# A graph layer and a mixture of experts: the down weights kept raw on chip and split block by block on ScalarE and VectorE

## What was changed

`w_first` is gone. All eight experts' down weights are loaded raw into `dn_raw` at the start of part B, behind the first three blocks' rows in the same queue. In each block ScalarE copies the expert's down weights to the high half and VectorE subtracts, into one of two buffers; ScalarE waits for all eight transfers ahead of block 0's copy. TensorE waits for `dnlo_ready` in each block and reads the buffer at a fixed address; its registers, and the eight blocks peeled from its loop, are gone. GpSimd only issues the adds. Two writes of fixed spare rows move from the end of part A into its loop, at step 3.

```diff
-        w_first = keep("w_first", [P, WC])
...
-            sp.dma_start(w_first[:], experts[:, 0, WC:2 * WC]).then_inc(w_first_loaded, 16)
...
                 if isinstance(i, int) and i == 3:
 
+                    sp.wait_ge(S["a_const"], 1)
+                    sp.dma_start(regions[E * REG:E * REG + BT, :].rearrange("(t p) d -> p t d", p=P), zero_rows[:]).then_inc(S["padded"], 16)
+                    sp.dma_start(out[T:T + BT, :].rearrange("(t p) d -> p t d", p=P), zero_rows[:, :, 0:D]).then_inc(S["padded"], 16)
                     sp.wait_ge(S["s_split"], 3)
...
-                    sp.dma_start(regions[E * REG:E * REG + BT, :].rearrange("(t p) d -> p t d", p=P), zero_rows[:]).then_inc(S["padded"], 16)
-                    sp.dma_start(out[T:T + BT, :].rearrange("(t p) d -> p t d", p=P), zero_rows[:, :, 0:D]).then_inc(S["padded"], 16)
...
-        w_hi = sb("w_hi", [P, E * WC], F32R)
-        w_lo = sb("w_lo", [P, E * WC], F32R)
+        dn_hi = sb("dn_hi", [P, 2, WC], F32R)
+        dn_lo = sb("dn_lo", [P, 2, WC], F32R)
+        dn_raw = sb("dn_raw", [P, E * WC])
...
-            for e in range(1, E):
-                sp.dma_start(w_lo[:, e * WC:(e + 1) * WC].bitcast(F32), experts[:, e, WC:2 * WC]).then_inc(S["w2_loaded"][e], 16)
+            for e in range(E):
+                sp.dma_start(dn_raw[:, e * WC:(e + 1) * WC], experts[:, e, WC:2 * WC]).then_inc(S["w2_loaded"][e], 16)
...
-            def split_down(e):
...
-                pool.tensor_copy(w_hi[:, c], src).then_inc(S["w2_hi"], 1)
-                pool.wait_ge(S["w2_hi"], e + 1)
-                pool.tensor_tensor(w_lo[:, c], src, w_hi[:, c].bitcast(F32), ALU.subtract).then_inc(S["w_split"], 1)
...
+            def split_down(j, par):
+                base = act.value_load(tile_exp[0:1, bass.ds(j, 1)], min_val=0, max_val=(E - 1) * WC)
+
+                wait_if(act, S["y_ready"], (j - 1) * BP)
+                if isinstance(j, int) and j == 0:
+                    for e in range(E):
+                        act.wait_ge(S["w2_loaded"][e], 16)
+                act.copy(dn_hi[:, par], dn_raw[:, bass.ds(base, WC)]).then_inc(S["dnhi_ready"], 1)
...
                 if inside(j, NB):
                     split_hidden(j, par, 1)
+                    split_down(j, par)
                 if inside(j + 2, NB):
                     split_up(j + 2, par)
...
+            def split_down(j, par):
+                base = dve.value_load(tile_exp[0:1, bass.ds(j, 1)], min_val=0, max_val=(E - 1) * WC)
+                dve.wait_ge(S["dnhi_ready"], j + 1)
+                dve.tensor_tensor(dn_lo[:, par], dn_raw[:, bass.ds(base, WC)], dn_hi[:, par].bitcast(F32),
+                                  ALU.subtract).then_inc(S["dnlo_ready"], 1)
...
+                if inside(j, NB):
+                    split_down(j, par)
                 if inside(j + 2, NB):
                     split_up(j + 2, par)
...
                     pe.wait_ge(S["hlo_ready"], j * 2)
-                    if waiting:
-                        pe.wait_ge(S["w_split"], pe.value_load(tile_num[0:1, bass.ds(j - 1, 1)], min_val=1, max_val=E))
+                    pe.wait_ge(S["dnlo_ready"], j)
...
-                            for lhs, rhs in ((hT_hi, w_hi), (hT_lo, w_hi), (hT_hi, w_lo)):
+                            for lhs, rhs in ((hT_hi, dn_hi), (hT_lo, dn_hi), (hT_hi, dn_lo)):
                                 last = pe.matmul(ps_Y[:, t, 0:D], lhs[:, 1 - par, k, t * P:(t + 1) * P],
-                                                 rhs[:, bass.ds(base + k * D, D)], start=(n == 0), stop=(n == 3 * KH - 1))
+                                                 rhs[:, 1 - par, k * D:(k + 1) * D], start=(n == 0), stop=(n == 3 * KH - 1))
```

More of the change, by code:

```diff
@@ L98, in gat_moe @@
         up_loaded = [sem(f"up_loaded_{n}") for n in range(E)]
-        w_first_loaded = sem("w_first_loaded")
         ident = keep("ident", [P, P])
@@ L119, in part_a @@
     add_after = v["add_after"]
-    experts, shared, s_raw, s_loaded, up_raw, up_loaded, w_first, w_first_loaded = (
-        v[k] for k in ("experts", "shared", "s_raw", "s_loaded", "up_raw", "up_loaded", "w_first", "w_first_loaded"))
+    experts, shared, s_raw, s_loaded, up_raw, up_loaded = (
+        v[k] for k in ("experts", "shared", "s_raw", "s_loaded", "up_raw", "up_loaded"))
     H, KH, out, regions, x2, stored = (v[k] for k in ("H", "KH", "out", "regions", "x2", "stored"))
@@ L1163, in part_b @@
     ident, tile_row, tile_exp, tile_num, regions, out = (v[k] for k in ("ident", "tile_row", "tile_exp", "tile_num", "regions", "out"))
-    REG, DX, w_first, w_first_loaded, up_raw, up_loaded, add_after, ADD_INC, stored, NG = (
-        v[k] for k in ("REG", "DX", "w_first", "w_first_loaded", "up_raw", "up_loaded", "add_after", "ADD_INC", "stored", "NG"))
+    REG, DX, up_raw, up_loaded, add_after, ADD_INC, stored, NG = (
+        v[k] for k in ("REG", "DX", "up_raw", "up_loaded", "add_after", "ADD_INC", "stored", "NG"))
     BP = BT // P
@@ L1189, in part_b @@
         names = ("xT_ready xhi_ready xlo_ready uphi_ready uplo_ready h_ready silu_ready "
-                 "hhi_ready hlo_ready y_ready y_scaled issued pool_held dve_held w2_hi w_split")
+                 "hhi_ready hlo_ready y_ready y_scaled issued pool_held dve_held dnhi_ready dnlo_ready")
         S = {n: sem("b_" + n) for n in names.split()}
@@ L1197, in part_b, with steps @@
         LOOPS = (NB - 7) // 8
-        def steps(eng, body, by_weights=False):
+        def steps(eng, body):
             for j in range(-1, 4):
[L1202 to L1208, removed]
+                body(j, j % 8)
+            with eng.Fori(0, LOOPS) as n:
                 for u in range(8):
@@ L1235, in _ @@
         def _(pool):
-            def split_down(e):
[L1237 to L1243, removed]
-                pool.tensor_copy(w_hi[:, c], src).then_inc(S["w2_hi"], 1)
-                pool.wait_ge(S["w2_hi"], e + 1)
-                pool.tensor_tensor(w_lo[:, c], src, w_hi[:, c].bitcast(F32), ALU.subtract).then_inc(S["w_split"], 1)
             def body(j, slot):
-                if isinstance(j, int) and 0 <= j + 2 < E - 2:
-                    split_down(j + 2)
                 if not inside(j - 1, NB):
@@ L1269, in body @@
                 hold(pool, S["issued"])
-            split_down(0)
             for par in range(2):
                 pool.wait_ge(stored[par], through(NG - 2 + par, par, 16))
[L1274 to L1282, removed]
+            steps(pool, body)
             for par in range(2):
@@ L1375, in _, with body @@
         def _(pe):
[L1377 to L1382, removed]
+            def body(j, slot):
                 par = slot % 2
-                if inside(j - 1, NB):
-                    base = start(slot - 1)
                 if inside(j, NB):
@@ L1417, in body @@
                         for k in range(KH):
-                            for lhs, rhs in ((hT_hi, w_hi), (hT_lo, w_hi), (hT_hi, w_lo)):
+                            for lhs, rhs in ((hT_hi, dn_hi), (hT_lo, dn_hi), (hT_hi, dn_lo)):
                                 last = pe.matmul(ps_Y[:, t, 0:D], lhs[:, 1 - par, k, t * P:(t + 1) * P],
-                                                 rhs[:, bass.ds(base + k * D, D)], start=(n == 0), stop=(n == 3 * KH - 1))
+                                                 rhs[:, 1 - par, k * D:(k + 1) * D], start=(n == 0), stop=(n == 3 * KH - 1))
                                 n += 1
                         last.then_inc(S["y_ready"], 1)
-                if inside(j + 1, NB):
-                    pe.reg_load(start_of[(slot + 1) % 4], tile_exp[0:1, bass.ds(j + 1, 1)])
-            steps(pe, body, True)
+            steps(pe, body)
 def kernel(**inputs):
```

## What the kernel has to compute

```python
def _L0_ffn_ref(x, gate_w, w1, w2, sg_gate, sg_up, sg_down):
    # 8192 rows of 256; E = 8 experts, H = 512 hidden, TOP_K = 2
    logits = xf @ gate_w.T * SCALE
    topk_w, idx = jax.lax.top_k(logits, TOP_K)
    topk_w = jax.nn.softmax(topk_w, axis=-1)
    comb = jnp.zeros((n, E), dtype=xf.dtype).at[jnp.arange(n)[:, None], idx].add(topk_w)
    h = jax.nn.silu(jnp.einsum('td,ehd->teh', xf, w1))
    eo = jnp.einsum('teh,edh->ted', h, w2)
    routed = jnp.einsum('te,ted->td', comb, eo)
    shared = jax.nn.silu(xf @ sg_gate.T) * (xf @ sg_up.T) @ sg_down.T
    return (routed + shared).reshape(b, s_len, d)
x = x + _L0_gnn_ref(_layernorm(x, axis=-1), adj, L0_gnn_W, L0_gnn_a)
x = x + _L0_ffn_ref(_layernorm(x, axis=-1), L0_ffn_gate_w, L0_ffn_w1, ...)
```

## The kernel as it stood

| | |
|---|---|
| profiled execution, its own time | 959.24 us |
| its span | 957.5 us |
| TensorE busy | 880.5 us (92%) |
| VectorE busy | 662.4 us (69%) |
| ScalarE busy | 501.1 us (52%) |
| GpSimd busy | 473.0 us (49%) |
| last work of part A, first transposes of part B | about 495.7 us, 500.96 us |
| seven transfers of down weights (512 KB each) issued | 501.48 to 504.97 us |
| 700 to 800 us: TensorE, VectorE, ScalarE, GpSimd busy | 100.0, 66.1, 61.9, 51.6 us |
| last down multiplications of the trace start | 939.12 us |

### Its profile

The page is one execution under the profiler, slowest core; times in us unless marked ns, Lnnn a source line. Parts: engine busy times, 40 slices in busy tenths (PEclk is TensorE's granted clock), DMA queues, the critical chain, the costliest instruction groups (busy, mean ns, idle before and its releaser), DMA issues. The chain is left out here.

```text
span 957.5 us, 21145 instructions
## 1 busy us (share of the span) xinstructions
PE 880.5 (92%) x6224; PEld 810.9 (85%) x6225; DVE 662.4 (69%) x1473; ACT 501.1 (52%) x830; POOL 473.0 (49%) x441
## 2 busy tenths in 40 slices
PE   5579999998999999999968999999999999999993
PEld 3468888887888888887858999999999999999993
DVE  5676778876678877776567966666666666666661
ACT  1444545554545554454425666666666666666651
POOL 3215444445444445444446976555555555555554
PEclk9779999999999999999998999999999999999997
DMA  8122732332332331112276366555555555554543
GB/s 290 62 77 68 281 102 90 107 118 74 99 102 87 105 96 58 56 68 70 90 206 216 50 114 106 88 84 87 85 88 89 89 89 89 89 89 84 92 55 37
DMA packets 79334, 96.39 MB, mean 101 GB/s; under 512 B 15280, under 2 KB 70832, under 8 KB 79152
## 3 DMA queue, kind: packets, MB, share of 16 engines
q1 hardware_dynamic: 52688, 59.74, 21.4%
q0 software_dynamic: 26592, 36.00, 20.6%
HBM read 48.63 MB, written 47.07 MB: 100 GB/s over the span
## 5 line engine op out<-in xcount | busy, mean ns | idle before, releaser
L1266 POOL DMA_INDIRECT out_rows<-y_sb,rows x142 | 226.1, 1592 | 191.7 <-DVE y_sb L1369 143.3
L394 POOL DMA_INDIRECT regions<-xn,scatter_row x128 | 129.7, 1013 | 87.9 <-DVEq L45 43.9
L1300 ACT ACTIVATE hid<-ps_H 128x512 f32<-128x512 f32 x142 | 84.9, 598 | 166.4 <-PE ps_H L1397 164.3
L1337 DVE TENSOR_TENSOR hT_lo<-hid,hT_hi 128x512 fp32r<-128x512 f32 x142 | 109.5, 771 | 83.2 <-ACT hT_hi L1307 83.0
L1419 PE MATMUL ps_Y<-w_hi,hT_hi 128*128 x568 | 165.2, 291 | 0.9 <-DVE y_sb L1369 0.8
L1397 PE MATMUL ps_H<-xT_hi,up_hi 128*128 128x256 f32 x568 | 160.2, 282 | 4.2 <-DVE xT_lo L1354 4.2
L1397 PE MATMUL ps_H<-xT_hi,up_lo 128*128 128x256 f32 x568 | 159.7, 281 | 0.0
L1419 PE MATMUL ps_Y<-w_lo,hT_hi 128*128 x568 | 159.4, 281 | 0.0
L1419 PE MATMUL ps_Y<-w_hi,hT_lo 128*128 x568 | 159.4, 281 | 0.0
L1397 PE MATMUL ps_H<-xT_lo,up_hi 128*128 128x256 f32 x568 | 159.4, 281 | 0.0
L1397 PEld LDWEIGHTS ps_H<-xT_hi,up_hi 128*128 128x128 f32 x568 | 107.7, 190 | 5.1 <-DVE xT_lo L1354 5.1
(11 more groups left out here) (193 smaller groups left out, 2035.0 us busy)
## 6 DMA issues: line engine op xcount, KB each, us to landing
rows<-regions SPq DMA_DIRECT2D x71, 265.0 KB
xT_sb<-in_x_cols SPq DMA_DIRECT2D x16, 512.0 KB
x_sb<-in_x SPq DMA_DIRECT2D x16, 512.0 KB
out_rows<-x SPq DMA_DIRECT2D x16, 512.0 KB
up_raw<-in_experts SPq DMA_DIRECT2D x8, 512.0 KB, 8.4
w_lo<-in_experts SPq DMA_DIRECT2D x7, 512.0 KB, 6.8
regions<-zero_rows SPq DMA_DIRECT2D x9, 265.0 KB
out_rows<-y_sb,rows POOLq DMA_INDIRECT x142, 3.9
```

The costliest lines, as they stand in the source:

```text
L394: pool.indirect_dma_start(out=regions, out_offset=bass.IndirectOffsetOnAxis(ap=scatter_row[:, par, c:c + 1], axis=0), in_=xn2[:, slot, c % ...
L1266: pool.indirect_dma_start(out=out, out_offset=bass.IndirectOffsetOnAxis(ap=rows[:, slot, t, D + E:DX].bitcast(U32), axis=0), in_=y_sb[:, s ...
L1300: act.activation(hid[:, ks], ps_H[:, ks], ACT.Silu).then_inc(S["silu_ready"], 1)
L1337: dve.tensor_tensor(hT_lo[:, par, ks], hid[:, ks], hT_hi[:, par, ks].bitcast(F32), ALU.subtract).then_inc(S["hlo_ready"], 1)
```

## Timing with the edit

The edit cost 0.59% of the run time.

The kernel took 960.32 us (958.83 to 962.78) against 955.41 us: slower, by a ratio of 1.0059 with an interval of 1.0035 to 1.0082. The profiled execution after took 962.69 us, with a span of 960.5 us; that of before took 959.24 us with a span of 957.5 us, which is above all five timed runs beside it (953.6 to 956.74). The traces therefore show 3.0 us of difference where the medians show 4.9.

The account below looks back on a forecast made before the run. TensorE, never idle in steady state, was taken to set the pace. Steady state 0, start +1.3, stall given back 0.6, last block about +1.3 and spare rows 0 summed to +2.0 us: 957.4 us, range 954 to 962.

Parts of the forecast that it names:

- Steady state: Second part, every block: the added ScalarE copy and VectorE subtract fit in the slack beside TensorE, 0 us.
- The wait at the start: Block 0 of the second part: ScalarE waits for all eight transfers, block 2's up multiplication starts later, +1.3 us.
- strongest way to a slowdown: Block 0: TensorE waits 3 us or more and its clock falls, 3.6 us more, 961 us in all.
- A later stall of 0.6 us given back by GpSimd: Second part: GpSimd's splits no longer stretch VectorE's operations, which gives back a later stall of 0.6 us.
- The last block: End of the second part: the last down split has no up multiplication to hide behind, about +1.3 us.
- The spare rows: End of the first part: their two writes leave a stretch where the last store comes later anyway, 0 us.

Follow-up runs that it names:

- the early wait: The kernel after, but ScalarE waits at block 0 for expert 0's down weights alone, for the other seven at block 3: 956.5 us, ratio 1.001 to the kernel before.
- the block 67 edit: The kernel after, but in block 68's step VectorE scales block 67's result ahead of the down and up splits: 958.01 us, ratio 1.0031 to the kernel before.

## Looking back

### Why the prediction was right in its direction and short in its size

The change cost time at two places, both outside the steady state, and the prediction named both; it made the first too small and got the second by another route than the true one. The forecast was 957.4 us, 2.0 more than before; 960.32 was measured, inside the range of 954 to 962 and on the side of "slower by over 0.3%", which had been given 0.36; the case held likeliest, within 0.3% of the kernel before (0.57), did not come.

**The main cause: ScalarE waits at block 0 for all eight experts' down weights, where only expert 0's are needed.** The eighth 512 KB transfer landed at 515.6 us, and TensorE, which had its other work for the block done at about 513.4, sat 4.9 us. With the wait cut to expert 0 the way from the end of part A to block 2 took 21.9 us instead of 29.2 (24.2 in the kernel before), and the kernel 956.5 us instead of 960.3. Of these 7.3 us, 4.95 are the later start of the first down multiplication and 2.35 its longer run at the lower clock. With the scaling of block 67 also moved ahead of the splits it took 953.94 us, a ratio of 0.9981 (0.9964 to 0.9997) to the kernel before. So the loss is in those two places. That the extra work in each block costs nothing is what the traces say, in which TensorE does not wait once between block 2 and the last down multiplication; the medians are less sharp, as both places were then shorter than in the kernel before (21.5 against 24.2 us, 23.4 against 24.3) and the kernel only 0.9 us faster.

**Steady state, forecast at 0 us: right.** VectorE's busy time in 100 us rose from 66.1 to 84.6 us, ScalarE's from 61.9 to 78.3, and TensorE did not wait once. The scaling of a result came 1.14 us later in the block, as the added subtract of 1.23 us should make it, and that fitted into the slack. The prediction gave a block 5.83 us; the trace of the kernel before has 6.09 us between the first up multiplications of most blocks. No term of the sum used this figure.

**The wait at the start, forecast at +1.3 us: mis-sized, it is +5.0 us.** Three more traces that keep this wait have +4.1 to +4.3 us. The prediction put the landing at 515.2, the first down multiplication at 517.5 and the up multiplication of block 2, with VectorE's input for it, at 520.5; the trace has 515.6 and 518.34, VectorE's input at 520.63, and the up multiplication only at 523.60. The first three look close, but part A ended 0.6 us earlier in this trace: counted from there, the first down multiplication began after 24.0 us and not 22.5, 1.4 us more than forecast. The larger part is the step behind. The sum left 3.0 us for the down multiplication, and it took 5.26 us, because the clock had fallen to 0.50 in TensorE's idle time: 2.3 us more. The prediction told of this fall as its strongest way to a slowdown and priced it at 3.6 us, but left it out of the sum. Its own times left TensorE idle for 2.8 us (514.74 to 517.5), and it took some 3 us of idle time to be what had brought the clock down before. At the end of part A the clock fell 4.2 us behind TensorE's last matmul in the kernel before (0.80 in the window of 498 to 500 us, the matmul ended at 495.0) and 2.7 us behind it in the kernel after (0.76 in the window of 496 to 498 us, ended at 494.3), so an idle time of 2.8 us was no ground to leave the fall out; the measured one was 4.9 us. With 30 unused matmuls in the idle time the clock stayed at 1.00 and the same down multiplication took 2.74 us. Where the fall came, it took 4.24 to 5.26 us, so the clock cost 1.3 to 2.5 us from one trace to another.

One term was not in the sum and worked the other way. In the kernel before, the up multiplication of block 2, which the forecast counts from, was itself late: it waited 1.37 us for VectorE, whose operations GpSimd's splits had stretched. Without these splits and with the wait cut, the stretch is 2.3 us shorter than in the kernel before. So 24.2 us less 2.3, plus 4.95 of wait, plus 2.35 of clock make the 29.2.

**A later stall of 0.6 us given back by GpSimd: right, 0.84 us.** The one stretch of transposes at 546.5 us, with the wait behind it, took 1.19 us before; in the kernel after each such stretch from there on takes 0.35, so 0.84 us came back.

**The last block, forecast at +1.3 us: near in size, wrong in its reason.** The prediction said that the last block's down split, with no up multiplication to hide behind, holds back the last down multiplication. It does hold it back (1.5 us of wait), and this costs nothing: its result was scaled at 945.2 us, and its add was issued at 952.06. The end is set by the adds of the last blocks, each waiting for those before to land. That chain starts with block 67's add, which waits for VectorE's scaling, and the down split ahead of the scaling pushes it back. The end took 26.2 us from block 70's up multiplication instead of 24.3 (25.7 to 26.9 in the other traces with this order). Of the 1.9 us, 1.1 are the later start of block 67's add against that up multiplication (2.95 us ahead of it instead of 4.07); 0.6 are longer links from there to block 70's first add, where one issue took 2.46 us, and 0.2 lie behind it. With block 67 scaled ahead of the splits it took 23.3 us, and the wait of 1.5 us was still there; that is more than was lost, as the scaling then also ran ahead of the up split. The same 1.14 us that the steady state swallows are thus paid once, where a chain hangs on the scaling.

**The spare rows, forecast at 0 us: the trace agrees.** Put back, they left TensorE's wait for the first rows at 5.8 us (6.1 in the kernel after), since the last store of part A is issued 5.3 us behind them. The times alone, 961.72 and 960.32 us, could not show a difference of this size.

**What the sum missed and no run settles: the pace in the middle.** Between block 2 and block 70 the kernel before took 414.0 us (413.2 without its stall), the kernel after 410.7. It would be tempting to credit the fixed addresses of the down weights. But TensorE's program is the same in the kernel after, in the one with the early wait, in the one with block 67 scaled first, in the one with both and in the one with the spare rows put back, and these took 410.7, 413.1, 411.1, 411.1 and 412.8 us. With a register address added it took 412.8 us, with unused matmuls added 410.8. An up multiplication of 24 matmuls takes 2.83 us or 2.73 us; in the quicker traces 18 to 22 of the 68 are of the short kind, in the slower ones 8 to 10. What picks the one or the other stays open. It is worth 2.4 us in a trace. The early wait saved 7.3 us in its stretch and 5.0 us in the span of its trace, and this 2.4 us is the larger part of the difference. It does not explain why the medians differ by only 3.8 us: put on top of the block 67 edit, the early wait saved 6.9 us in its stretch and 6.2 us in the span, with the same middle in both (411.1 us), and the medians differ by 4.1 us (958.01 and 953.94). The traces are one execution each, and that of the kernel after was 2.4 us above its median; what the other executions had in the seam is not on record.

### What to carry to other kernels

A wait for everything that will ever be needed, put ahead of the first use, costs what is left of the whole load at that point; wait for the first piece there and for the rest some blocks later. An idle time of TensorE such as the 4.9 us here is to be priced with the clock that falls in it, in the sum and not beside it. Before an operation is put ahead of another on an engine with slack, look at what hangs on the second one at the kernel's end: slack in the steady state is none in a serial tail.

### What the runs showed of the hardware that was not expected

- The clock. In the kernel after, TensorE idled from about 513.4 us, and the granted clock fell some 4 us later, in the window of 516 to 518 us (0.88), and was back at 1.00 after about 6 us of work at 0.50. In the kernel with the block 67 edit the fall came later, with 0.57 in the windows from 518 to 522 us, and its down multiplication took 4.24 us instead of 5.26. The same wait of 4.7 to 4.9 us thus costs a different amount from one trace to another.
- VectorE beside GpSimd. In the kernel before, the subtract `hT_lo<-hid,hT_hi`, both of whose inputs lie in SBUF, took up to 2.885 us while GpSimd split weights, and `xT_lo`, which reads one input from PSUM, at most 0.694 us in the same stretch:

```profile
L1337 DVE TENSOR_TENSOR hT_lo<-hid,hT_hi x17: 675/736/2885, 507.7 to 559.4; 128x512 fp32r<-128x512 f32 x17
```

```profile
L1354 DVE TENSOR_TENSOR xT_lo<-ps_X,xT_hi x9: 676/691/694, 502.7 to 554.6; 128x512 fp32r<-128x512 f32 x9
```

  (minimum, median and maximum in ns, by tile, 500 to 560 us). In the kernel after, with no split on GpSimd, the same subtract took at most 0.695 us. The Trainium skill, "SBUF — State Buffer", section "🔬 SBUF: two separate sides", says that VectorE and GpSimd share one pair of ports under an exclusive lock, and that a VectorE operation with two SBUF inputs takes part in it against a GpSimd operation that reads SBUF; by that rule, the trace agrees.
- GpSimd's issue of an indirect add took 1705 ns in the mean in the kernel after and 1592 ns before, and the longest 2.51 us and 2.17 us. What lengthened them is not shown.
